# Building the pre-mixed queries of the fourth layer in four pieces in place of one

## The edit

The one product for an image becomes four, each of two heads (512 elements in a partition). Piece 0 follows the rotary sum in step 2, pieces 1 and 2 come behind the division in step 3, and piece 3 comes in step 0 of the image itself, behind the division and ahead of the copy for the next image. For the first image, pieces 0 to 2 are made during the layer norm. The semaphore is raised once a piece; TensorE waits for three pieces at an image's step 0 and for all four at its step 1.

```diff
-            def l3_qx(b, u):
+            def l3_rope(b, u):
...
                 pool.tensor_tensor(qk3[:, u, :], cos3[:, :], sin3[:, :], ALU.add).then_inc(l3["rope"], 1)
                 pool.wait_ge(l3["rope"], b + 1)
-                pool.tensor_tensor(qx3[:, u, :, :], qk3[:, u, 0:HW].unsqueeze(1).broadcast_to([P, H2, HW]),
-                                   wpre[:, :].unsqueeze(2).broadcast_to([P, H2, HW]), ALU.mult).then_inc(l3["qx"], 1)
+                l3_qx(u, 0)
+
+            def l3_qx(u, j):
+
+                h = slice(2 * j, 2 * j + 2)
+                pool.tensor_tensor(qx3[:, u, h, :], qk3[:, u, 0:HW].unsqueeze(1).broadcast_to([P, 2, HW]),
+                                   wpre[:, h].unsqueeze(2).broadcast_to([P, 2, HW]), ALU.mult).then_inc(l3["qx"], 1)
...
+                    if s % 4 == 0:
+                        l3_qx(s // 4, 3)
                     if not isinstance(b, int) or b + 1 < B:
                         if s % 4 == 0:
                             l3_h(b + 1, 1 - s // 4)
                         if s % 4 == 2:
-                            l3_qx(b + 1, 1 - s // 4)
+                            l3_rope(b + 1, 1 - s // 4)
+                        if s % 4 == 3:
+                            l3_qx(1 - s // 4, 1)
+                            l3_qx(1 - s // 4, 2)
...
                 if g == 2:
-                    l3_qx(0, 0)
+                    l3_rope(0, 0)
+                    l3_qx(0, 1)
+                    l3_qx(0, 2)
...
-                    if s % 4 == 0:
-                        pe.wait_ge(l3["qx"], b + 1)
+                    if s % 4 < 2:
+                        pe.wait_ge(l3["qx"], 4 * b + (3, 4)[s % 4])
```

## The computation

```python
q = q * cos + rotate_half(q) * sin
k = k * cos + rotate_half(k) * sin
dots = jnp.einsum('bhid,bhjd->bhij', q, k) * scale
dots = jnp.einsum('bhij,gh->bgij', dots, Wpre)
attn = jax.nn.softmax(dots, axis=-1)
attn = jnp.einsum('bhij,gh->bgij', attn, Wpost)
out = jnp.einsum('bhij,bhjd->bhid', attn, v)
out = out.transpose(0, 2, 1, 3).reshape(b, n, H * DH)
return out @ Wo.T + bo
```

## Baseline

| | us |
|---|---|
| median of 3 executions | 1272.15 (1271.67 to 1277.7) |
| span of the profiled execution | 1276.4 |
| TensorE matmul busy | 930.3 (73%) |
| VectorE busy | 880.1 (69%) |
| GpSimd busy | 632.7 (50%) |
| ScalarE busy | 630.0 (49%) |
| of 880 to 1080 us, inside the fourth layer's attention: TensorE | 175.64 |
| the same stretch: VectorE | 159.97 |
| the same stretch: GpSimd | 112.34 |
| the same stretch: ScalarE | 87.26 |

### One profiled run, no edit

One profiled execution on the slowest core, in us unless ns is written; L12 is line 12 of the kernel. 1 busy time (PEld: TensorE's weight loads), 2 busy tenths in 40 slices (PEclk: granted clock), 3 DMA queues, 4 the chain that ended last, 5 costly groups with the idle time before them and its releaser, 6 DMA issues. The chain is left out here.

```text
span 1276.4 us, 24261 instructions
## 1 busy us (share of the span) xinstructions
PE 930.3 (73%) x7886; PEld 765.6 (60%) x7886; DVE 880.1 (69%) x1885; ACT 630.0 (49%) x1906; POOL 632.7 (50%) x445
## 2 busy tenths in 40 slices
PE   4777769956999999991036634889989989989107
PEld 2555547845777777771024423788878878878106
DVE  6999955666788778877700007777887787785656
ACT  4999955574676667760012206434444434444111
POOL 4888842234555455550047855655655565563010
PEclk9999979975999999995558866989999899999558
DMA  8500000000000000004013343000000000000202
GB/s 269 149 0 0 1 2 0 0 1 1 2 1 0 0 0 0 0 1 132 4 49 55 54 74 84 1 1 1 0 0 0 0 0 0 0 1 1 66 2 71
DMA packets 44504, 32.67 MB, mean 26 GB/s; under 512 B 3102, under 2 KB 41150, under 8 KB 44454
## 3 DMA queue, kind: packets, MB, share of 16 engines
q1 hardware_dynamic: 38567, 27.59, 7.6%
q0 software_dynamic: 5888, 4.46, 2.5%
HBM read 19.03 MB, written 12.88 MB: 25 GB/s over the span
## 5 line engine op out<-in xcount | busy, mean ns | idle before, releaser
L879 ACT ACTIVATE arena<-ps,arena 128x256 f32<-128x256 f32 x256 | 117.7, 472 | 75.0 <-DVE arena L1375 72.8
L597 POOL TENSOR_TENSOR arena<-arena 128x1024 f32<-128x1024 f32 x64 | 121.1, 1892 | 64.3 <-DVE arena L1365 64.2
L534 POOL TENSOR_TENSOR arena<-arena 128x1024 f32<-128x1024 f32 x64 | 121.1, 1893 | 63.2 <-DVE arena L1169 62.6
L814 ACT ACTIVATE arena<-ps,arena 128x256 f32<-128x256 f32 x256 | 117.7, 472 | 48.3 <-DVE arena L1177 44.8
L1850 PE MATMUL ps<-arena,wdn 128*128 128x128 f32 x1024 | 141.3, 297 | 0.0
L1850 PEld LDWEIGHTS ps<-arena,wdn 128*128 128x128 f32 x1024 | 134.0, 211 | 0.0
L1812 PE MATMUL ps<-arena,wdn 128*128 128x256 f32 x512 | 124.4, 387 | 3.4 <-POOL wdn L589 2.0
L526 POOL TENSOR_TENSOR rrs<-rve,work 128x1 f32<-128x1 f32 x64 | 35.2, 550 | 181.1 <-DVE rve L1132 181.1
L1375 DVE TENSOR_REDUCE arena<-ps 128x4 f32<-128x1024 f32 x64 | 78.0, 1218 | 47.0 <-PE ps L1812 47.0
L1812 PEld LDWEIGHTS ps<-arena,wdn 128*128 128x128 f32 x512 | 96.1, 196 | 15.3 <-POOL wdn L589 2.2
L1177 DVE TENSOR_REDUCE arena<-ps 128x4 f32<-128x1024 f32 x64 | 77.7, 1214 | 7.9 <-PE ps L1669 7.9
(11 more groups left out here) (291 smaller groups left out, 2374.9 us busy)
## 6 DMA issues: line engine op xcount, KB each, us to landing
rows_d<-big SPq DMA_DIRECT2D x2, 2048.0 KB, 8.7
big<-sums_d SPq DMA_DIRECT2D x8, 512.0 KB, 7.2
big<-in_x SPq DMA_DIRECT2D x4, 512.0 KB, 9.5
sums_d<-wdn SPq DMA_DIRECT2D x1, 2048.0 KB, 10.8
sums_d<-tt SPq DMA_DIRECT2D x1, 2048.0 KB, 15.6
out<-wdn SPq DMA_DIRECT2D x8, 256.0 KB, 2.1
arena<-in_wup SPq DMA_DIRECT2D x8, 170.5 KB, 2.5
wdn<-in_wdn SPq DMA_DIRECT2D x1, 1360.0 KB
```

Source lines behind the costliest of these rows:

```text
L534: pool.tensor_tensor(p2[:, u, :, :], p2[:, u, :, :], rc2[:, u, :].unsqueeze(2).broadcast_to([P, 4, HW]), ALU.mult).then_inc(l2["norm"], 1)
L597: pool.tensor_tensor(p3[:, u, :, :], p3[:, u, :, :], rc3[:, u, :].unsqueeze(2).broadcast_to([P, 4, HW]), ALU.mult).then_inc(l3["norm"], 1)
L814: act.activation(p2[:, u, h, :], ps[:, 2 * u + h // 2, (h % 2) * HW:(h % 2 + 1) * HW], ACT.Exp, bias=mx2[:, u, h:h + 1], accum_out=sm2[:, ...
L879: act.activation(p3[:, u, h, :], ps[:, 2 * u + h // 2, (h % 2) * HW:(h % 2 + 1) * HW], ACT.Exp, bias=mx3[:, u, h:h + 1], accum_out=sm3[:, ...
```

## On the chip

Faster: a run takes 4.0% less time than it did.

The changed kernel takes 1223.61 us (median of 4, 1218.13 to 1225.8) against 1272.34 us of the kernel before: a ratio of 0.9599, 95% interval 0.9569 to 0.963. The medians differ by 48.7 us; the ratio makes it 51.0 us of 1272.34 (47.1 to 54.8). The profiled executions have spans of 1222.0 and 1276.4 us, 54.4 apart: the profiled one of before is at the slow end of its runs (1277.7 us against a median of 1272), so the two spans lie further apart than the medians.

What follows compares the result with a forecast made beforehand. TensorE was taken to bound the fourth layer's attention except where it waits for VectorE's mixed values, 40.1 us in 14 waits. Saving 14 x 2.5 = 35 us, with perhaps 0.5 us in the first image, gave 1236 us, range 1229 to 1248.

Steps and rivals of the forecast that it cites:

- The normalisation stands still because a long GpSimd operation holds something it needs: Fourth layer's attention: VectorE's row normalisation takes 3.76 us, not 0.34, ending with GpSimd's 2048-element product; with pieces, one piece's hold.
- The mixed values come 2.4 to 2.6 us earlier, 0.3 us of each wait stays, and 14 times 2.5 us are saved, 35 us: TensorE's waits for VectorE's mixed values, 40.1 us in 14: of 2.85 us some 0.3 stays, 35 us saved.
- The time is 1236 us, 1229 to 1248: Whole kernel: 1236 us, range 1229 to 1248; chance of faster by over 0.5% 0.95.
- The second and third pieces fall where VectorE does other work, and the fourth leaves GpSimd's copy for the next image just in time: Pieces 1 and 2 after the next GpSimd product, piece 3 ahead of the copy, where 1.0 us more fits, barely.
- The first image may gain 0.5 us: First image of the fourth layer's attention: a possible gain of 0.5 us.
- Each more operation has a fixed cost of 0.1 to 0.2 us: Three more GpSimd operations cost 0.1 to 0.2 us each, on an engine idle over 6 us in each image.
- The way to the other side: Pieces each stop VectorE 1 us, later ones delaying copy and products: 0.5 us more per image, about 1280 us; slower 0.02.

## Review

### Why the prediction was right about the mechanism and wrong about the size

The main cause: in 14 of the 16 images a 2048-element product on GpSimd (3.60 us) held VectorE's 128x128 row normalisation for 3.76 us in place of 0.34, which made the mixed values late for TensorE, the engine that bounds the stage. In pieces, the hold is 1.19 us, TensorE's waits for the mixed values fall from 40.1 to 4.5 us, and its clock no longer drops in those waits, which shortens its own work in this stage by 17.0 us. With all four pieces made back to back where the one product was, the kernel took 1219.0 us; with the product whole but moved out of the normalisation's way it took 1235.0 us and the normalisation 0.34 us; with VectorE made 2.4 us later by other means the gain vanished (1271.2 us).

- **The normalisation stands still because a long GpSimd operation holds something it needs.** Right. Over three lengths of that operation (1.04, 1.89, 3.60 us) the normalisation took 1.19, 2.04 and 3.76 us. The Trainium skill, page "SBUF — State Buffer", section "Who interferes with whom", has this as a rule: VectorE in a mode that uses two ports, which a `tensor_scalar` can enter, contends with GpSimd for a shared pair of ports, and the one that loses "fully blocks" until the other's instruction is over. The traces agree with the block: the hold lasts as long as the whole GpSimd operation, and it is over between two operations that follow each other without a gap. By the same section the one that issues first gets the pair; the starts that the trace of the kernel before records are 947.32 for VectorE and 947.40 for GpSimd, and VectorE was the one held, so the order of the recorded starts does not tell here which one is blocked.
- **The mixed values come 2.4 to 2.6 us earlier, 0.3 us of each wait stays, and 14 times 2.5 us are saved, 35 us.** Right: the normalisation is 2.57 us shorter (3.76 to 1.19), 4.5 us left in 14 waits (0.32 each), 35.6 us saved.
- **The time is 1236 us, 1229 to 1248.** Wrong: 1223.6 us. The step that failed is the one from 35 us of waits to the time, which left TensorE's own operations at the durations they had. A term was missing that measured 17.0 us between the two traces: TensorE's granted clock in the middle of this stage was 0.94 and became 1.00. In one wait of 2.86 us of the kernel before, the clock fell to 0.50 and the 24 products behind it took 6.51 us in place of 3.84; 10 of the 14 waits had such slower products behind them. The clock row of the page before, two of whose slices in this stage read 8, was there to be read, and so were products with a mean of 297 ns that in single images took less. That it is the waits and not GpSimd is shown by the run in which VectorE was late through work of its own: clock 0.95, products at 295 ns, time that of the kernel before. The Trainium skill, page "TensorE: Matmul & The Clock Gate", section "A second HAM failure mode: psum-queue depth-cycling", tells of a throughput lowered by "the re-throttle/re-warm cost paid between bursts"; the rows here show such a cost, 2.88 us behind that one wait of 2.86 us.
- **The second and third pieces fall where VectorE does other work, and the fourth leaves GpSimd's copy for the next image just in time.** Right in the image read: the second and third held nothing, and the copy ended 0.24 us before its use. There the next row normalisation met the fourth piece, and the first of its two operations took 0.57 us; nothing waited for it.
- **The first image may gain 0.5 us.** It didn't: TensorE's first scores start at 790.61 us, before at 790.52. The one wait for queries, 2.0 us before and 2.1 after, is the second image's.
- **Each more operation has a fixed cost of 0.1 to 0.2 us.** Right, 0.19: four pieces take 4 x 1.04 = 4.16 us in place of 3.60, on an engine with time to spare.
- **The way to the other side: pieces that each stop VectorE in turn, and a late copy, give 1280 us.** It did not come: with the pieces spread, only the first met the normalisation that the mixed values wait behind, and even four pieces in a row stopped it only for the first of them (1.19 us).

### What to carry to other kernels

Where an operation takes ten times as long in one place of the loop as in another, and ends together with an operation of another engine that it exchanges no data with, suspect that the other holds it. Shorten the other operation or move it: here the first took the operation from 3.76 us to 1.19 and the second to 0.34. Then look at what waits behind the held operation, not at the busy shares: GpSimd was busy for half the time, and TensorE waited for it by name for only some 4 us of this stage. And where the engine that bounds the kernel is TensorE, price a wait by its length plus what the clock loses with it: read the granted clock around a few of the waits before summing.

### What the runs showed of the hardware that was not expected

Waits of nearly 3 us in TensorE's work cost more than themselves, irregularly: behind four of the 14 the 16 products took 1.95 us, and the granted clock of the 10 us around one of them (950 to 960 us) was 1.00; behind the other ten they took 3.14 to 3.62 us, and where it was read in single microseconds the clock had fallen to 0.50. With waits of about 1.2 us an image (the product in two pieces: 16.2 us in 14) the clock was 1.00 from 850 to 1100 us.

VectorE's operations differ in what GpSimd does to them. Beside a 3.60 us product, the maxima over PSUM, the statistics of 128 elements and a `tensor_scalar` of one element a partition ran at their usual 1.22, 0.28 and 0.15 us; the `tensor_scalar` of 128 elements was held to the end of the product. Why the one of a single element was not held wasn't tried.
